# Hard attention on one core: eight heads packed as bits and unpacked, against four heads packed as the bytes of an integer

### Which function is being tuned?

```python
def _L3_gnn_ref(x, adj, WQ, WK, WV, we, be):
    HEADS, HEAD_DIM, n = 8, 32, x.shape[0]
    Q = (x @ WQ.T).reshape(n, HEADS, HEAD_DIM).transpose(1, 0, 2)
    K = (x @ WK.T).reshape(n, HEADS, HEAD_DIM).transpose(1, 0, 2)
    V = (x @ WV.T).reshape(n, HEADS, HEAD_DIM).transpose(1, 0, 2)
    energy = Q @ we.T + be
    attn = jnp.einsum('hqd,hkd->hqk', Q, K) * SCALING + energy
    attn = attn + jnp.where(adj > 0, 0.0, -jnp.inf)
    attn = jax.nn.softmax(attn, axis=-1)
    hard = (attn == jnp.max(attn, axis=-1, keepdims=True)).astype(jnp.float32) / HEADS
    out = jnp.einsum('hqk,hkd->hqd', hard, V)
    return out.transpose(1, 0, 2).reshape(n, EMBED)
...
x = x + _L3_gnn_ref(h, adj, L3_gnn_WQ, L3_gnn_WK, L3_gnn_WV, L3_gnn_we, L3_gnn_be)
```

### What was edited?

- The picks of four heads, not eight, go into one pack. The scaled identities are 2^6, 2^14, 2^22 and 2^29, so that each head's pick sets one bit in its own byte of a 32-bit integer. ScalarE's copy writes that integer (512 per part, eight parts a tile), and the matmuls with the values read each head's byte as a 1-byte float at a step of four bytes. VectorE's unpack is gone.
- The fourth byte's bit stands for a number 16 times smaller; GpSimd multiplies those columns of the output by 16.
- The picks have one buffer instead of two, and the packed integers two, one for each set of four heads. A pack may run as soon as its four heads have their picks.
- The masks are made by GpSimd, two tiles ahead, instead of by ScalarE.
- The slots of packs and values on TensorE are set anew.

```diff
+BYTE_BITS = (2.0 ** 6, 2.0 ** 14, 2.0 ** 22, 2.0 ** 29)
+LAST_BYTE_UP = 16.0
...
-        hb = [at(A_F + 16384 + 2048 * b, [N], U8) for b in range(2)]
-        bits = at(A_W, [N], U8)
...
-        picks = [at(A_SG + 16384 * b, [H, N], F8) for b in range(2)]
...
+        picks = at(A_SG, [H, N], F8)
+        quads = [at(A_SG + 16384 + 8192 * b, [N], I32) for b in range(2)]
+        quad_bytes = [q.bitcast(F8).rearrange("p (n b) -> p b n", b=4) for q in quads]
...
-                def pack(g):
-
-                    need(pe, sg_ok, n * 8)
-                    need(pe, pe_ok, n * 4 - 4 + g)
+                def pack(d, part):
+                    quad, g = part // 4, part % 4
+                    if g == 0:
+                        need(pe, sg_ok, n * 8 - 8 * d + 4 * quad + 4)
+                    need(pe, qd_ok, n * 8 - 8 * d + part)
                     pe.sem_inc(gate_t, 1)
                     for kb in range(TC):
-                        for h in range(H):
+                        for h in range(4):
                             j = TC * g + kb
-                            c = P * kb
-                            last = pe.matmul(psum[:, 6, c:c + P], picks[1 - par][:, h, P * j:P * j + P],
-                                             head_bit[:, h], start=(h == 0), stop=(h == H - 1))
+                            last = pe.matmul(psum[:, 6, P * kb:P * kb + P], picks[:, 4 * quad + h, P * j:P * j + P],
+                                             byte_bit[:, h], start=(h == 0), stop=(h == 3))
                     last.then_inc(pk_ok, 1)
 
                 def values(d, h):
-                    need(pe, up_ok, n * 8 - 8 * d + h + 1)
+                    need(pe, qd_ok, n * 8 - 8 * d + 4 * (h // 4) + 4)
...
-                        last = pe.matmul(psum[:, 7, 64 * h:64 * h + 64], hb[h % 2].bitcast(F8)[:, P * j:P * j + P],
+                        last = pe.matmul(psum[:, 7, 64 * h:64 * h + 64], quad_bytes[h // 4][:, h % 4, P * j:P * j + P],
                                          G[:, j, :, DH * h:DH * h + DH], start=(j == 0), stop=(j == T - 1))
...
-        PE_PACK, PE_VALUES = (4, 7, 9, 11), (14, 15, 16, 17, 18, 19, 20, 21)
-        DVE_UNPACK, ACT_TAKE, ACT_MASK = (11, 12, 13, 14, 15, 16, 17, 18), 1, 5
+        PE_PACK = (15, 17, 19, 21, 23, 25, 27, 29)
+        PE_VALUES = (26, 28, 30, 31, 32, 34, 36, 37)
...
-                def unpack(d, h):
-                    need(dve, pe_ok, n * 4 + 4 - 4 * d)
-                    need(dve, av_ok, n * 8 - 8 * d + h - 1)
-
-                    dve.tensor_scalar(hb[h % 2].bitcast(U16), bits.bitcast(U16), abs(6 - h), 0x4040,
-                                      ALU.logical_shift_left if h <= 6 else ALU.logical_shift_right,
-                                      ALU.bitwise_and).then_inc(up_ok, 1)
...
                 def sign(h):
                     need(act, tt_ok, n * 16 + slots(n).index((h, 1)) + 1)
-                    if h == 0:
-                        need(act, pk_ok, n * 4 - 4)
...
+                    if h % 4 == 0:
+                        need(act, pk_ok, n * 8 - 8 + h + 4)
...
-                def to_bits(g):
-                    need(act, pk_ok, n * 4 - 4 + g + 1)
-                    need(act, up_ok, n * 8 - 8)
-                    act.activation(bits[:, CH * g:CH * g + CH], psum[:, 6, :], ACT.Copy, bias=float(2 ** H - 1)
-                                   ).then_inc(pe_ok, 1)
...
+                def keep_quads(d, part):
+                    quad, g = part // 4, part % 4
+                    need(act, pk_ok, n * 8 - 8 * d + part + 1)
+                    if g == 0:
+                        need(act, av_ok, n * 8 - 8 * d - 8 + 4 * quad + 4)
+                    act.activation(quads[quad][:, CH * g:CH * g + CH], psum[:, 6, :], ACT.Copy, bias=sum(BYTE_BITS)
+                                   ).then_inc(qd_ok, 1)
...
+                    part, d = (h + 4, 1) if h < 4 else (h - 4, 0)
+                    if has(n, d):
+                        keep_quads(d, part)
...
         def l3_pool(pool):
+            def mask(m, par):
+                nc.gpsimd.tensor_scalar(m3[par], no_edge[:, m], -NEG,
+                                        sc[:, 7:8], ALU.mult, ALU.add).then_inc(m3_ok, 1)
...
+                last_byte = o_hl[:, 0].rearrange("p (q b d) -> p q b d", q=2, b=4)[:, :, 3]
+                pool.wait_ge(od_ok, n * 3 + 1)
+                pool.sem_inc(gate_p3, 1)
+                nc.gpsimd.tensor_scalar(last_byte, last_byte, LAST_BYTE_UP, 0.0, ALU.mult, ALU.add).then_inc(od_ok, 1)
...
-            with pool.Fori(0, T // 2) as i:
-                take(i * 2, i, 0)
-                take(i * 2 + 1, i, 1)
+            pool.wait_ge(l3c, 2)
+            mask(0, 0)
+            mask(1, 1)
+            for n in range(T):
+                if n + 2 < T:
+                    pool.wait_ge(tt_ok, 16 * (n + 1))
+                    mask(n + 2, n % 2)
+                take(n, n // 2, n % 2)
```

More of the change, by code:

```diff
@@ L110, in adjacency_net @@
         ones16 = sb("ones16", [P, P], F16)
-        head_bit = sb("head_bit", [P, H, P], BF16)
+        byte_bit = sb("byte_bit", [P, 4, P], BF16)
         wsc = sb("wsc", [P, 6, 9], F32)
@@ L193, in load_pool @@
             nc.gpsimd.tensor_scalar(off_diag[:], ident32[:], -1.0, 1.0, ALU.mult, ALU.add).then_inc(consts_ok, 1)
-            for h in range(H):
-                nc.gpsimd.tensor_scalar(head_bit[:, h], ident32[:], 2.0 ** h, 0.0, ALU.mult, ALU.add
+            for b in range(4):
+                nc.gpsimd.tensor_scalar(byte_bit[:, b], ident32[:], BYTE_BITS[b], 0.0, ALU.mult, ALU.add
                                         ).then_inc(consts_ok, 1)
@@ L303, in load_vector @@
                 row_stats(dve, fronts[0], t)
-            dve.wait_ge(consts_ok, 6 + H)
+            dve.wait_ge(consts_ok, 6 + 4)
         def set_diagonal_aside(dve):
@@ L1418, in adjacency_net @@
         ms.append(at(A_END - 8 * ms_row, [2, ms_row], F32)[:, :, ms_row - HB:])
-        picks = [at(A_SG + 16384 * b, [H, N], F8) for b in range(2)]
[L1420 to L1423, removed]
+        picks = at(A_SG, [H, N], F8)
+        quads = [at(A_SG + 16384 + 8192 * b, [N], I32) for b in range(2)]
+        quad_bytes = [q.bitcast(F8).rearrange("p (n b) -> p b n", b=4) for q in quads]
+        names = ("scores", "row_min", "picks", "packed", "quads", "values", "out_hi", "out", "mask")
+        sc_ok, tt_ok, sg_ok, pk_ok, qd_ok, av_ok, oa_ok, od_ok, m3_ok = (sem("l3_" + n) for n in names)
         xt_ld, st_ok = [sem("l3_x0"), sem("l3_x1")], [sem("l3_stored0"), sem("l3_stored1")]
@@ L1489, in step @@
                         scores(s)
+                    for part in range(8):
+                        for d in range(2):
+                            if PE_PACK[part] == 16 * d + s and has(n, d):
+                                pack(d, part)
                     for h in range(H):
[L1491 to L1498, removed]
+                        for d in range(3):
+                            if PE_VALUES[h] == 16 * d + s and has(n, d):
+                                values(d, h)
             pe.wait_ge(k_early, 16 * 4 * (C - 1))
             steps(pe, step)
-        PE_PACK, PE_VALUES = (4, 7, 9, 11), (14, 15, 16, 17, 18, 19, 20, 21)
-        DVE_UNPACK, ACT_TAKE, ACT_MASK = (11, 12, 13, 14, 15, 16, 17, 18), 1, 5
+        PE_PACK = (15, 17, 19, 21, 23, 25, 27, 29)
+        PE_VALUES = (26, 28, 30, 31, 32, 34, 36, 37)
         def l3_vector(dve):
@@ L1536, in step @@
                         scan(s)
[L1537 to L1541, removed]
             dve.tensor_scalar(sc[:, 6:7], kG[:, WV:WV + 1], 1.0 / 16, None, ALU.mult).then_inc(l3c, 1)
@@ L1552, in sign @@
                     need(act, tt_ok, n * 16 + slots(n).index((h, 1)) + 1)
-                    if h == 0:
-                        need(act, pk_ok, n * 4 - 4)
-                        if isinstance(n, int) and n == 0:
-                            act.wait_ge(q_saved, 16 * K * C)
+                    if h % 4 == 0:
+                        need(act, pk_ok, n * 8 - 8 + h + 4)
+                    if isinstance(n, int) and n == 0 and h == 0:
+                        act.wait_ge(q_saved, 16 * K * C)
                     act.sem_inc(gate, 1)
-                    act.activation(picks[par][:, h].rearrange("p (a b) -> p a b", a=2), ms[h % 4], ACT.Sign, bias=row_min[:, 1, h:h + 1],
+                    act.activation(picks[:, h].rearrange("p (a b) -> p a b", a=2), ms[h % 4], ACT.Sign, bias=row_min[:, 1, h:h + 1],
                                    scale=-1.0, saturate=False).then_inc(sg_ok, 1)
-                def to_bits(g):
-                    need(act, pk_ok, n * 4 - 4 + g + 1)
-                    need(act, up_ok, n * 8 - 8)
-                    act.activation(bits[:, CH * g:CH * g + CH], psum[:, 6, :], ACT.Copy, bias=float(2 ** H - 1)
-                                   ).then_inc(pe_ok, 1)
[L1567 to L1576, removed]
+                def keep_quads(d, part):
[5 more added lines that the diff above has]
```

(20 more changed lines are left out.)

### What did one profiled run look like?

The page is one execution under the profiler, slowest core; times in us unless marked ns, Lnnn a source line. Parts: engine busy times, 40 slices in busy tenths (PEclk is TensorE's granted clock), DMA queues, the critical chain, the costliest instruction groups (busy, mean ns, idle before and its releaser), DMA issues.

```text
span 1097.1 us, 22528 instructions
## 1 busy us (share of the span) xinstructions
PE 890.1 (81%) x8352; PEld 598.3 (55%) x8352; DVE 842.5 (77%) x1576; ACT 699.5 (64%) x822; POOL 165.7 (15%) x275
## 2 busy tenths in 40 slices
PE   2547999999689884469889896768888888888985
PEld 2446566666447563325445454416665666656665
DVE  3977678888645666677697466489999999999993
ACT  3965766666430103336577575468889899898893
POOL 1024000000338935003101002000100000000101
PEclk9567999999899996859899698969999999999999
DMA  9900000000000000000000003980000000000000
GB/s 349 409 7 1 1 1 1 0 1 1 10 1 1 1 1 1 1 1 1 1 1 1 1 1 115 254 178 2 17 14 10 10 10 19 10 10 10 11 21 11
DMA packets 24927, 40.95 MB, mean 37 GB/s; under 512 B 2080, under 2 KB 21792, under 8 KB 22816
## 3 DMA queue, kind: packets, MB, share of 16 engines
q1 hardware_dynamic: 20272, 35.92, 10.3%
q10 hardware_dynamic: 4592, 4.20, 1.2%
HBM read 31.72 MB, written 8.39 MB: 37 GB/s over the span
## 4 chain that ended last, share of the span: by engine, by line
issue 35%; PE 18%; POOL 7%; DVE 7%; ACT 3%; DMA 0%; SPq 0%; POOLq 0%; ACTq 0%; DVEq 0%
PE psum L430 3%; PE psum L1092 2%; PE psum L1093 2%; PE psum L1094 2%; PE psum L1078 2%; PE psum L1082 2%; POOL arena L961 2%; DVE arena L1206 1%; PE psum L1080 1%; POOL arena L963 1%; POOL arena L964 1%; POOL arena L960 1%; POOL arena L1597 1%; PE psum L409 1%; DVE arena L1219 1%
## 5 line engine op out<-in xcount | busy, mean ns | idle before, releaser
L1558 ACT ACTIVATE arena<-arena,row_min 128x2048 fp8e4<-128x2048 f32 x128 | 253.5, 1996 | 38.0 <-DVE row_min L1521 36.6
L1460 PE MATMUL psum<-arena 128*128 128x512 f16 x512 | 153.4, 407 | 55.7 <-DVE row_min L1521 43.0
L1521 DVE CUSTOM_DVE_ANT_0 arena<-psum,arena,row_min 128x1024 f32<-128x1024 f32 x128 | 163.7, 1281 | 1.8 <-PE psum L1460 0.8
L1521 DVE CUSTOM_DVE_ANT_0 arena<-psum,arena 128x1024 f32<-128x1024 f32 x128 | 155.9, 1220 | 9.2 <-PE psum L1460 6.4
L1473 PEld LDWEIGHTS psum<-head_bit,arena 128*128 128x128 fp8e4 x2048 | 117.0, 98 | 18.0 <-issue 14.5
L1473 PE MATMUL psum<-head_bit,arena 128*128 128x128 bf16 x2048 | 125.2, 219 | 1.9 <-issue 1.7
L1483 PEld LDWEIGHTS psum<-arena 128*128 128x128 fp8e4 x2048 | 78.8, 100 | 42.2 <-issue 33.8
L615 PE MATMUL psum<-arena 128*128 128x512 f16 (+1 forms) x384 | 92.9, 379 | 1.0 <-POOLq L142 1.0
L1460 PEld LDWEIGHTS psum<-arena 128*128 (+1 forms) x512 | 38.9, 100 | 98.3 <-issue 42.9
L1483 PE MATMUL psum<-arena 128*128 128x64 f16 x2048 | 85.3, 196 | 5.7 <-DVE arena L1530 4.7
L1092 PE MATMUL psum<-arena 128*128 128x257 f16 x256 | 77.1, 301 | 7.9 <-ACT arena L1126 6.6
(11 more groups left out here) (228 smaller groups left out, 1772.7 us busy)
## 6 DMA issues: line engine op xcount, KB each, us to landing
arena<-adj SPq DMA_DIRECT2D x16, 1024.0 KB, 7.5
qk_rows<-arena SPq DMA_DIRECT2D x16, 256.0 KB, 4.2
arena<-qk_rows SPq DMA_DIRECT2D x12, 256.0 KB, 5.7
arena<-qk_rows SPq DMA_DIRECT2D x4, 768.0 KB, 12.7
arena<-x ACTq DMA_DIRECT2D x1, 2048.0 KB, 26.3
x_save<-arena SPq DMA_DIRECT2D x1, 2048.0 KB, 7.3
arena<-qk_rows SPq DMA_DIRECT2D x16, 128.0 KB, 5.3
arena<-x_save SPq DMA_DIRECT2D x16, 128.0 KB, 2.0
```

The costliest lines, as they stand in the source:

```text
L1460: last = pe.matmul(psum[:, 2 * buf + c, :], q4[:, h, bass.ds(n * P, P)], k4[:, h, HB * q + CH * c:HB * q + CH * c + CH], start=True, stop= ...
L1521: dve.tensor_tensor_reduce(ms[h % 4][:, q], psum[:, 2 * buf:2 * buf + 2, :].rearrange("p a b -> p (a b)"), m3[par][:, HB * q:HB * q + HB], ...
L1558: act.activation(picks[par][:, h].rearrange("p (a b) -> p a b", a=2), ms[h % 4], ACT.Sign, bias=row_min[:, 1, h:h + 1], scale=-1.0, satura ...
```

### How long did it take before?

| what | value |
|---|---|
| median of three runs | 1086.17 us (1085.42 to 1087.39) |
| the profiled execution: its own time, its span | 1098.84 us, 1097.1 us |
| busy over the span: PE, DVE, ACT, POOL | 81%, 77%, 64%, 15% |
| 880 to 940 us (inside the attention stage): PE, DVE, ACT, POOL busy of 60 us | 50.74, 58.05, 55.05, 4.38 us |
| 820 to 880 us: PE, DVE, ACT, POOL busy of 60 us | 51.40, 58.06, 53.08, 2.94 us |
| 1000 to 1060 us: PE, DVE, ACT, POOL busy of 60 us | 52.06, 58.30, 53.59, 2.93 us |
| granted TensorE clock in 820 to 1097 us, of full speed | 0.95 to 0.99 |
| Sign (ACT, L1558) | 128, mean 1996 ns |
| scan (DVE, L1521), first and second half | 128 each, mean 1220 and 1281 ns |
| unpack (DVE, L1530) | 128, mean 424 ns |
| output copy (ACT, L1585), in 780 to 1060 us | 12, mean 670 ns |
| mask (ACT, L1571) | mean 1988 ns |
| pack (PE, L1473) | 2048 matmuls, weight load mean 98 ns |
| values (PE, L1483) | 2048 matmuls, weight load mean 100 ns |

### What was predicted before the run?

VectorE was taken to fill the attention tile (21.4 of 22.18 us), with ScalarE the limit after the change. 27 us from 15 tiles and 5 us at the end gave 1086 - 27 - 5 = 1054 us, range 1043 to 1074 us.

### Faster or slower?

Change in run time: -3.3%.

The changed kernel takes 1052.70 us (1051.97 to 1053.52), the kernel before 1086.78 us in the same session: a ratio of 0.9666, with a 95% interval of 0.9631 to 0.9700. That is 34.1 us less; 32 us were forecast.

The account below looks back on a forecast made before the run.

Parts of the forecast that it names:

- ScalarE would become the limit: Attention tile: without unpacks VectorE needs 18.8 us; ScalarE's eight Signs, eight copies and one output copy make 20.6 us.
- off the path: Attention stage: GpSimd is nearly idle, so the mask made there does not lengthen the tile; ScalarE loses 2 us.
- The size of the tile's gain: Attention stage: a tile goes from 22.18 to 20.4 us, 1.8 us less in each of 15 tiles, 27 us.
- The end of the kernel: After the last Sign: shorter packs save 4 us, the last eight unpacks go, GpSimd's added operation takes some back: 5 us.
- The way to a slower kernel: TensorE: every-fourth-byte weight loads half exposed, 6.4 us more a tile, tile 25.4 us, kernel about 1130 us; slower 0.09.
- The lesser couplings: Attention tile: three engines, each within two microseconds of the limit, hold each other up, eating only part of the gain.

### Why was the prediction right?

The kernel went from 1086.8 to 1052.7 us, 34.1 us less; 1054 us, 32 us less, had been forecast. The mechanism was right, in that the full engine of a tile (128 rows, 16 of them) was relieved and the next one set the pace; that the total came so close is partly luck, as told below. The main cause is that VectorE no longer unpacks: it was the fullest engine of a tile of the attention stage, 58.1 of 60 us busy. Taking the unpacks alone out of the kernel before, so that its matmuls with the values read the packed bytes and its output is not the reference's, saved 21.1 us (1091.07 to 1069.96 us on one chip) and brought the tile from 22.58 to 21.17 us. Putting eight operations of the same form back into the changed kernel raised the tile from 20.05 to 21.82 us, with VectorE busy 59.82 of 60 us again. The other 13 us or so came only with the masks moved to GpSimd, which gained nothing before the unpacks were gone. The packs of four heads, by which the changed kernel can do without unpacks, do not shorten the tile by themselves, since they cost ScalarE four more copies: with no unpacks and the masks on ScalarE the kernel took 1069.96 us with packs of eight and 1077.85 us with packs of four.

- That ScalarE would become the limit was right. In the changed kernel it is busy 58.7 to 59.4 of every 60 us from 760 to 1000 us of the span, VectorE 56.9 to 57.5. With the masks given back to it at a place where no scan waits for them the tile grew by 1.8 us to 21.87 us, about the length of the mask: ScalarE has no room left. In the kernel before the same masks cost nothing: moved to GpSimd alone they changed the time by a factor of 0.9992 (0.9952 to 1.0033). The move pays only together with the lost unpacks. That it is "off the path" on GpSimd was right too; a mask takes 1.98 us there, as on ScalarE (1.99 us).
- The size of the tile's gain was 1.8 us in the forecast and is 2.53 us between the profiled executions, in two parts. One tile of 22.18 us had been taken for all, but it is among the shorter ones: thirteen of them average 22.58 us. And the tile after was put at 20.4 us, by adding busy times (2.00 us a Sign); the starts of Sign, copy and next Sign lie 1.89 and 0.48 us apart, 8 x 2.37 + 0.57 = 19.5 us, and 20.05 us with the waits. Both errors made the gain too small, and up to the end of the last Sign the profile shows 32.7 us where 27 were forecast.
- The end of the kernel was put at 5 us and gained 5.8 us from the last Sign's end on, 21.15 to 15.4 us. A round of pack and copy fell from 2.68 to 1.83 us.
- The sum of these is 38.4 us by the profiles and 34.1 us by the medians. The profiled execution of the kernel before was 12 us slower than its median, 6.9 us of it or so ahead of the attention stage; where the other 4 us lie stays open. Against the profiles the forecast of 32 us was 6 us short; that the medians came within 2 us of it was luck.
- The way to a slower kernel, weights at every fourth byte that load slowly, did not come about. The weight loads of the matmuls with the values have the same median in both kernels, 97 ns, their matmuls 192 ns, and sixteen of them take 0.64 us in both. The Trainium skill, page "TensorE: Matmul & The Clock Gate", section "Weight-path perf modes", says that the fast weight load reads its columns packed or strided; these traces agree, for a step of four one-byte elements, in that the load costs the same.
- The lesser couplings, which were only to eat up part of the gain, were there, and small: ScalarE waits 0.63 us for a pack in one of the tiles read, VectorE 0.5 to 0.7 us for a Sign. Work added to VectorE showed them too: four operations of the unpack's form a tile, 1.3 us, made the tile 0.83 us longer, though VectorE had seemed to have about 1 us free. They can be large when an operation stands in the wrong place: with the masks on ScalarE after the sixth Sign the next tile's first scan waited 3.11 us, the tile took 23.93 us and the kernel 1105.67 us; three Signs earlier it took 1077.85 us.

### What carries over to other kernels?

When the fullest engine of a pipeline is relieved, work out the sum of each of the others, from starts and not from busy times, over a mean of tiles: here ScalarE stopped the tile at 20.05 us, 1.2 us above the 18.8 us that VectorE's scans need. Moving work off an engine that is not the limit brings nothing by itself (a ratio of 0.9992 for the masks) and may be worth its full length once the limit has moved there (1.8 us a tile). Work for a later tile belongs as early in the order as its buffers allow, because a late one can stop the whole chain of engines: here the mask made three Signs earlier saved 2.1 us a tile.

### What did the runs show of the hardware?

A wait of TensorE for another engine can be followed by a fall of its clock. From 750 to 1060 us of the kernel before TensorE waited seven times about 2 us for a score bank that VectorE still read; after six of these waits its clock fell from 2.4 to 1.2 GHz for some microseconds, after the one at 892.20 us it did not. TensorE's timeline and windows, with a fall and without:

```profile
936.86 0.60 PE L1460 MATMUL psum<-arena 128*128 128x512 f16 x2 [2.04 <-DVE row_min L1521]
...
939.03 1.06 PE L1483 MATMUL psum<-arena 128*128 128x64 f16 x16
...
936.00:944.00 8.00, 6.69 (x97) 4.77 (x98) 7.55 (x16) 5.83 (x4) 0.00 (x0) 0.79 0.00 0
...
892.20 0.60 PE L1460 MATMUL psum<-arena 128*128 128x512 f16 x2 [2.04 <-DVE row_min L1521]
...
892.00:896.00 4.00, 3.35 (x57) 2.29 (x58) 3.74 (x10) 4.00 (x3) 0.00 (x0) 1.00 0.00 0
```

Sixteen matmuls with the values take 1.06 us there and 0.64 us elsewhere, and this tile took 22.85 us from Sign to Sign (920.81 to 943.66), its neighbour without the fall 22.18 us. In the changed kernel the clock stands at 1.00 from 760 us to the end of the last tile. How much of the gain this is was not measured by itself; of the thirteen tiles between output copies in the kernel before, the five with a fall average 22.96 us and the eight others 22.34 us, so some 3 us in all by estimate. A full VectorE alone does not bring the falls: with eight added operations a tile VectorE was as full, and TensorE's clock stayed at 1.00.

GpSimd and VectorE can hold each other up, by the kind of operation. The scans, which read one operand from PSUM and one from SBUF, were not slowed by the masks on GpSimd: a mean of 1224 and 1279 ns in the changed kernel, where none took more than 1284 ns, against 1220 and 1281 ns before. An added operation of 16-bit words from SBUF to SBUF, 0.42 us as a rule, took 0.73 us when it began while GpSimd made a mask. Thirteen operations of that run began so, and every one ended 0.27 to 0.29 us after the mask, however early it had begun. The longest took 1.01 us:

```profile
924.39 1.98 POOL L1581 TENSOR_SCALAR arena<-arena,sc 128x2048 f32<-128x2048 uint8 x1
...
925.64 1.01 DVE L1529 TENSOR_SCALAR arena<-arena 128x1024 uint16<-128x1024 uint16 x1
```

The Trainium skill, page "SBUF — State Buffer", section "SBUF: two separate sides", says that the two engines share a pair of ports, which a GpSimd operation or a VectorE operation in a two-port mode, whichever starts first, holds for the whole instruction while the other is blocked. The thirteen ends behind the mask's end agree with that, and so do the scans, with one operand in SBUF; in which mode VectorE ran no trace shows.
